# Moving a 51 MB DRAM-to-DRAM copy to the head of ScalarE's queue in a four-layer graph kernel

## What was changed

The copy becomes ScalarE's first instruction; its two waits, for the 19 constant loads and for the 4 table loads, stand behind it and behind the store of the padding rows.

```diff
         @block.scalar
         def _(act):
             S = nc.scalar
-            act.wait_ge(loads, 16 * n_const)
-            act.wait_ge(tables, 64)
-
             act.dma_start(x1[0:N, :].rearrange("(a r) f -> a (r f)", a=800), x.rearrange("(a r) f -> a (r f)", a=800)).then_inc(x1_set, 16)
             act.wait_ge(zero_ready, 2)
             act.dma_start(x1[N:NP, :].rearrange("(p r) f -> p (r f)", r=4), zero[0:(NP - N) // 4, 0:4 * D]).then_inc(x1_set, 16)
+            act.wait_ge(loads, 16 * n_const)
+            act.wait_ge(tables, 64)
```

## What the kernel has to compute

```python
edge_index = jnp.stack([src, dst])
h = jnp.maximum(_layernorm(x, axis=-1), 0.0)
x = x + _L0_gnn_ref(h, edge_index, edge_attr_64, ...)   # MLP of x[src], x[dst], edge_attr; segment_sum by src
h = jnp.maximum(_layernorm(x, axis=-1), 0.0)
x = x + _L1_gnn_ref(h, edge_index, edge_weight, ...)    # weighted rows of src, segment_sum by dst, linear
h = jnp.maximum(_layernorm(x, axis=-1), 0.0)
x = x + _L2_gnn_ref(h, edge_index, ...)                 # two graph convolutions with degree norms
h = jnp.maximum(_layernorm(x, axis=-1), 0.0)
x = x + _L3_gnn_ref(h, src, dst, ...)                   # rows of src, segment_sum by dst, linear
```

## Where the time went without the edit

| | |
|---|---|
| time, median of 3 runs | 6502.61 us (6496.01 to 6509.43) |
| profiled execution | 6507.73 us, span 6505.8 us |
| busy share | PE 83%, PEld 65%, DVE 70%, ACT 44%, POOL 59% |
| copy of x, its DMA queue | 915 packets, 51.38 MB |
| all DMA | 841.65 MB, mean 129 GB/s |

### One profiled run, no edit

The page is one execution under the profiler, slowest core; times in us unless marked ns, Lnnn a source line. Parts: engine busy times, 40 slices in busy tenths (PEclk is TensorE's granted clock), DMA queues, the critical chain, the costliest instruction groups (busy, mean ns, idle before and its releaser), DMA issues.

```text
span 6505.8 us, 121831 instructions
## 1 busy us (share of the span) xinstructions
PE 5427.8 (83%) x32564; PEld 4224.2 (65%) x32564; DVE 4569.9 (70%) x15852; ACT 2866.4 (44%) x7253; POOL 3843.2 (59%) x3601
## 2 busy tenths in 40 slices
PE   0388888888887999999899999999997777767777
PEld 0255555555555777777677777777776667656666
DVE  8244444444445999999777777777767888878888
ACT  0133333333334888888322222222222333367777
POOL 1577777777776555555333333333326777777776
PEclk9988888888888999999999999999999999999999
DMA  9533333333333555555322222222226777756666
GB/s 207 179 66 65 65 65 65 65 65 65 65 65 82 181 181 181 181 181 180 111 80 82 82 80 82 81 80 83 81 68 205 242 242 246 242 164 182 182 182 171
DMA packets 571151, 841.65 MB, mean 129 GB/s; under 512 B 177675, under 2 KB 255929, under 8 KB 570297
## 3 DMA queue, kind: packets, MB, share of 16 engines
q1 hardware_dynamic: 411846, 557.30, 27.7%
q0 software_dynamic: 158336, 232.35, 17.4%
q10 hardware_dynamic: 915, 51.38, 2.4%
HBM read 555.73 MB, written 336.12 MB: 137 GB/s over the span
## 4 chain that ended last, share of the span: by engine, by line
PE 39%; POOL 19%; issue 15%; DVE 15%; DMA 8%; ACT 2%; DVEq 1%; POOLq 0%; SPq 0%; ACTq 0%
PE bank L1528 11%; PE bank L1533 10%; POOL x L627 8%; POOL rows L615 7%; PE bank_pair L1600 4%; POOL rows L659 4%; PE bank L1639 3%; PE bank L1568 3%; DMA x<-mout,sidx 3%; DMA rows<-x,wgidx 2%; DVE eq L1056 2%; DMA rows<-z,wgidx 2%; PE bank_pair L1593 2%; PE bank L1561 2%; DVE stats L798 2%
## 5 line engine op out<-in xcount | busy, mean ns | idle before, releaser
L659 POOL DMA_INDIRECT rows<-x,wgidx x1176 | 1168.5, 994 | 682.9 <-ACT xn L1223 355.4
L659 POOL DMA_INDIRECT rows<-h,wgidx x588 | 588.4, 1001 | 1137.5 <-DVE wgidx L1043 974.0
L1056 DVE TENSOR_SCALAR eq<-node_no,win_key 128x512 fp32r<-128x512 f32 x2352 | 1008.9, 484 | 10.3 <-PE bank_pair L1593 6.8
L615 POOL DMA_INDIRECT rows<-in_x_dram,gidx x784 | 775.4, 989 | 282.9 <-issue 221.4
L798 DVE BATCH_NORM_STATS2 stats<-rows 128x6 f32<-128x128 f32 x1960 | 426.4, 280 | 596.5 <-DMA rows<-in_x_dram,gidx 534.8
L1593 PE MATMUL bank_pair<-rows,eq 128*128 128x128 f32 x4704 | 582.0, 282 | 221.9 <-DMA rows<-z,wgidx 127.6
L659 POOL DMA_INDIRECT rows<-z,wgidx x588 | 612.5, 1042 | 250.3 <-issue 161.2
L1528 PE MATMUL bank<-gw,nhid 128*128 128x128 f32 x6272 | 732.6, 275 | 1.8 <-issue 1.8
L627 POOL DMA_INDIRECT x<-mout,sidx x392 | 639.1, 1630 | 137.0 <-issue 117.9
L1528 PEld LDWEIGHTS bank<-gw,nhid 128*128 128x128 f32 x6272 | 715.8, 192 | 3.0 <-issue 3.0
L1217 ACT ACTIVATE sd<-mv,eps_c 128x3 f32<-128x3 f32 (+1 forms) x490 | 143.3, 292 | 1299.9 <-DVE mv L802 1298.1
(11 more groups left out here) (155 smaller groups left out, 11275.8 us busy)
## 6 DMA issues: line engine op xcount, KB each, us to landing
na<-x SPq DMA_DIRECT2D x392, 256.0 KB
x<-nt SPq DMA_DIRECT2D x196, 256.0 KB
h<-no SPq DMA_DIRECT2D x196, 256.0 KB
na<-h SPq DMA_DIRECT2D x196, 256.0 KB
z<-no SPq DMA_DIRECT2D x196, 256.0 KB
na<-z SPq DMA_DIRECT2D x196, 256.0 KB
nb<-x SPq DMA_DIRECT2D x196, 256.0 KB
x<-no SPq DMA_DIRECT2D x196, 256.0 KB
```

The lines of the kernel that those rows point to most:

```text
L615: pool.indirect_dma_start(rows[:, new.slot(), s, :], None, of, bass.IndirectOffsetOnAxis(ap=gidx[:, new.slot(), s:s + 1], axis=0))\
L659: pool.indirect_dma_start(rows4(t)[:, s, :], None, of, bass.IndirectOffsetOnAxis(ap=wgidx[:, t.slot(4), s:s + 1], axis=0))\
L1056: ins = V.tensor_scalar(eq[:, t.slot(), s, :].bitcast(F32R), node_no[:, :], win(win_key, t)[:, s:s + 1], None, ALU.is_equal)
```

## Timing with the edit

The kernel now needs 1.9% more time.

The kernel after takes 6626.46 us (6618.64 to 6630.38, 4 runs) against 6506.02 us (6496.01 to 6511.35, 4 runs) before: 1.0188 times as long, 95% interval 1.0176 to 1.0201, or 120.4 us more. The range of the prediction ended at 6600 us. The profiled execution's span is 6625.9 us against 6505.8.

A forecast was written before the change was run, and what follows sets the result against it. The prediction took a serial preparation (lists, count, gathers) to hold up all layers. Lists +87 us and the gathers' wait -33 us gave +54 us, so 6556 us, range 6520 to 6600 us.

The forecast's parts named there:

- small transfers crawl beside the copy: On the 16 DMA engines shared with the copy, each small piece was to take 3.5 to 3.6 us per engine.
- nothing hides the delay: VectorE's edge count starts with the lists and takes its 130 us again; nothing later waits for the copy.
- the gathers' wait shrinks: Behind the last block gather, the wait falls from 35.91 to 2.5 us with the copy gone: about 33 us back.
- the lists at about 104 us: Four list loads beside the copy, 28 rows per engine, take about 100 us; lists land 87 us later than before.
- +54 forecast: Whole kernel: lists 87 us later, less 33 us from the gathers' shorter wait, makes 54 us more.
- The prediction's strongest rival: Lists land within some 10 us of before, only the gathers' gain stays: about 6475 us; faster by over 0.2%: chance 0.09.

## Review

### Why the prediction had the direction right and the size too small

**The main cause.** The kernel became 1.0188 times as long (1.0176 to 1.0201, 120.4 us) because the edge lists, 0.8 MB that the whole preparation waits for, now share the DMA engines with a 51 MB copy in packets of 64,000 bytes, and reach VectorE at 169.4 us instead of 17.0. With one wait added, so that the copy starts when the lists are in and otherwise as early as it can, the time was 0.9998 of the kernel before (0.9989 to 1.0008): all of the loss hangs on this overlap. It also grows with the length of the overlap: with only half of the copy at the head the lists came at 92.8 us and the loss was 0.62% (0.45 to 0.79).

**Right: small transfers crawl beside the copy.** The prediction took 3.5 to 3.6 us per small packet and engine from two loads that ran beside the copy before. In the kernel after each engine passed a packet of the copy every 3.1 us, and with each list loaded as 96 and 15 rows instead of 111 exactly one small packet went with each, 205 and 205 in 40 us. The Trainium skill, "DMA: Bandwidth & Descriptors", section "Queues, rings and completion order", states that an engine goes round its queues and changes only between packets; the 205 to 205 agree. With the copy in packets of 5,120 bytes at nearly the same rate in bytes (12.46 MB for 13.25 in 40 us), the lists landed at 59.8 us and the time was 1.0009 (1.0 to 1.0019). So it is the packet's size that costs, not the bandwidth.

**Right: nothing hides the delay, and the gathers' wait shrinks.** VectorE's count, from the lists to the first gather, and GpSimd's issue of the gathers kept their lengths, 130.7 and 60.1 us. The wait behind the last gather fell from 35.9 to 2.4 us; 33 us back was the forecast, 33.5 came.

**Wrong: the lists at about 104 us.** This is the step that failed: four list loads of "111 rows each, 28 per engine: about 100 us". The lists came at 169.4 us, 65 us later, which is the whole error of the sum (+54 forecast, +118.9 found in the trace). What was mis-sized is the number of packets that the busiest engine has to pass, and it has two parts.

First, the rows were not on 16 engines. Only 38 list packets passed in 40 us, what 3 engines give at 12.9 turns each. Four loads of 37 rows on each of three engines would need 148 x 3.1 = 459 us, so most rows waited until the copy ran out, near 158 us. Meanwhile SyncE was held in the issue of a list load, so that the last one went out at 157.4 us; it landed 12 us later. The loads of edge attributes that the rate came from have 128 rows, which do divide over 16 engines; the rate carried over, the placement did not. The Trainium skill, "DMA: Bandwidth & Descriptors", section "Why a DMA increments its semaphore by 16 and not by 1", says that a DMA is cut over the largest number of engines up to 16 that divides its outermost dimensions; for 111 that is 3, as the packet counts have it. Loading each list as 96 and 15 rows raised the packets from 38 to 205 in 40 us and brought the lists to 147.1 us and the time to 1.0137 of the kernel before.

Second, even with the rows spread so, and all list loads issued by 7.1 us, the lists came 43 us after the forecast, because 28 counts rows alone. By 147.2 us 130 packets of 4 bytes had passed beside the lists' 448 rows, and in the trace each takes a turn like a row. A list's three loads (96 rows, 15 rows and a short last row) give the busiest engine 6, 1 and 1 rows and a 4-byte packet behind each, 11 turns per list and 44 in all instead of 28, and 44 x 3.1 = 136 us from the first list packet at 8.2 us gives 145 us. The last such packet passed at 146.66 us and VectorE began at 147.13, so next to nothing of the delay is a lag behind the last packet.

**Left out: the lists are not all that stands in the way of a gain.** The prediction's strongest rival, 33 us gained, asked only for lists that slip through beside the copy. With the lists at 17 us again and the copy issued at 16.9 us nothing was gained: the blocks' stores, which the gathers need next, then waited for the copy to end, and the last gather landed 5 us later than before. No run let the lists through beside the copy within 10 us of their old time, as the rival had it; the nearest, with packets of 5,120 bytes, had them 43 us late, and the gathers' shorter wait made up for 33.5 us of that.

### What to carry to other kernels

Before a large copy is moved ahead, list the small transfers that will then run beside it, and ask which of them starts the critical chain; each of its packets pays one packet of the copy per turn and engine, so count packets per engine, not bytes. Look at the outer size of each small load: 111 rows passed as three engines would pass them, 96 + 15 as sixteen. If a large copy has to run early, let it wait for the loads that the chain starts with, or cut it into small packets, and see in the packet count that they really are small.

### What the runs showed of the hardware that was not expected

- With list loads of 111 rows SyncE's queue passed 38 packets in 40 us beside the copy, with 96 + 15 rows 205; without the copy the split alone brought the lists from 17.0 to 8.8 us.
- Packets of 4 bytes wait for a turn beside the copy as rows of 1,792 bytes do: 130 of the 704 small packets of the split lists had under 512 bytes, and the lists' last packets passed one about every 3.3 us, whether of 1,792, 1,088 or 4 bytes.
- Asking for 10,000 adjoining pieces of 5,120 bytes instead of 800 of 64,000 left the copy at 915 packets; dealt out in turn with b=16 they gave 10,115.
- An issue can be held while the copy runs: SyncE spent 107.84 us in one issue of a 1.1 KB row. With the copy in 10,115 packets ScalarE was held in the same way, 157.98 us in the issue of the store of the padding rows, right behind the copy on its own queue.
